# Second attention with scores a head ahead and a third buffer of exponentials; POOL's splits behind the norm

### What does this kernel compute?

```
# L0 feed-forward                      # L1 attention, 16 heads, HEAD_DIM 8
h = silu(gate(h)) * up(h)              q1,k1,q2,k2,v = split(x @ Wqkv)
x = x + gb * down(h)                   A1 = causal_softmax(q1 k1) v ; A2 = causal_softmax(q2 k2) v
                                       diff = A1 - lam * A2 ; diff = diff / rms(diff) * (1 - LAMBDA_INIT)
                                       x = x + ga * (diff @ Wproj)
```

### Which lines change?

In the second attention, TensorE makes the scores of head i+1 in step i, behind the transposes of head i-2; the values of the first batch come before its loop. ScalarE takes the exponentials of a head before it copies the transposed probabilities of the head two before. The exponentials have three buffers in place of two; the third lies where `pt` lies. The projection, and what finishes a batch behind it, come one step later. In the feed-forward POOL loads the next input behind the norm of this one, and then zeroes and splits.

```diff
@@ -141,7 +141,9 @@
         h = sb("h", [P, 2, CC, T], F32R)
         qk = sb("qk", [P, 2, 2, 2, T], F32R)
         v = sb("v", [P, 2, 2, TT, 512], F32R)
-        pt = sb("pt", [P, 2, 2, TT, T], F32R)
+        with nc.sbuf_tensor("pt", [P, 2, 2, TT, T], F32R) as pt:
+            pass
+        pt_f = sb("pt_f", [P, 2048])
         mask_r = sb("mask_r", [P, P], F32R)
         ident_r = sb("ident_r", [P, P], F32R)
         with nc.sbuf_tensor("ot", [P, 4, 2, T], F32R) as ot:
@@ -198,7 +200,12 @@
             return work[:, (512, 768, 1536, 1792)[k % 4]:][:, 0:T]
 
 
-        pc = work[:, 0:1536].rearrange("p (s m n) -> p s m n", s=2, m=2)
+        pc_places = (work[:, 0:768], work[:, 768:1536], pt_f[:, 0:768])
+
+        def pc(i):
+
+            return pc_places[SCORES_IN[i % H1]].rearrange("p (m n) -> p m n", m=2)
+
         v1 = work[:, 1536:2048].rearrange("p (t n) -> p t n", t=TT)
         ptf = raw[:, 2, 0:768].rearrange("p (s n) -> p s n", s=2)
         x_early = spare[:, 0:512].rearrange("p (t n) -> p t n", t=TT)
@@ -549,17 +556,24 @@
                     fetch(j + RING)
 
             zeros = [a[:, n:n + 1024] for a in (q_first, q_second) for n in range(0, 4096, 1024)]
-            for b in range(B):
+            def next_input(b):
+
                 pool.wait_ge(xn_ok, at(xn_ok, B + b))
                 if b == 0:
                     pool.wait_ge(proj_done, at(proj_done, B - 1, H0 - 1))
                 pool.wait_ge(x_store, at(x_store, b + 1, 15))
                 pool.dma_start(x_early, x_steps[B + b + 1]).then_inc(early_in, 16)
-                if b == 0:
-                    pool.wait_ge(raw2_used, NB)
-                    for j in range(RING):
-                        fetch(j)
+
+            next_input(0)
+            pool.wait_ge(raw2_used, NB)
+            for j in range(RING):
+                fetch(j)
+            for b in range(B):
                 rstd_stage(B + b + 1)
+                if b < B - 1:
+                    next_input(b + 1)
+                else:
+                    pool.wait_ge(xn_ok, at(xn_ok, 2 * B))
                 link(nc.gpsimd.memset(zeros[b].bitcast(F32), 0.0))
                 job(b)
             pool.sem_inc(zero_ok, 1)
@@ -751,6 +765,19 @@
             nc.scalar.activation(warm[:, :], mhalf[:, 0:1], ACT.Exp)
 
             def head_step(b, i, cur=True, prev=True, following=True):
+                if cur:
+                    j = scores_before(i)
+                    if j > i - 3 and (j >= 0 or prev):
+                        act.wait_ge(t_full, at(t_full, b, j))
+                    act.wait_ge(e_max, at(e_max, b, i))
+                    for t in range(TT):
+                        keys = (t + 1) * P
+                        for m in range(2):
+                            last = nc.scalar.activation(pc(i)[:, m, t * P:t * P + keys],
+                                                        scores(i, t)[:, m * keys:(m + 1) * keys], ACT.Exp,
+                                                        bias=nmax1[:, i % 2, t, m:m + 1],
+                                                        accum_out=den1[:, i, t, m:m + 1])
+                        last.then_inc(e_exp, 1)
                 n = i - 2
                 if n >= 0 and cur or n < 0 and prev:
                     act.wait_ge(t_full, at(t_full, b, n))
@@ -761,16 +788,6 @@
                     act.wait_ge(av_done, at(av_done, b - 1, H1 - 1))
                     nc.scalar.activation(v1[:, :, :].rearrange("p t n -> p (t n)"), tr_ps[:, :], ACT.Copy
                                          ).then_inc(v1_ok, 1)
-                if cur:
-                    act.wait_ge(e_max, at(e_max, b, i))
...
-                        last.then_inc(e_exp, 1)
                 if i == PREP_AT and cur:
                     prep(b + 2 * B + 1)
                 if following and i in NARROW_AT:
@@ -779,7 +796,7 @@
                     act.wait_ge(dt_full, at(dt_full, b - 1))
                     nc.scalar.activation(dr[:, 0], tr_ps[:, :].rearrange("p (c n) -> p c n", c=CC), ACT.Copy
                                          ).then_inc(dr_hi, 1)
-                if i == DIFF_AT + 2 and prev:
+                if i == DIFF_AT + 3 and prev:
                     finish(b + 2 * B - 1, tr_ps)
 
             for i in range(H1):
@@ -819,7 +836,7 @@
             tail(0, 1, 2)
             for k in range(EK):
                 if k == 3:
-                    tail(*range(3, DIFF_AT + 3))
+                    tail(*range(3, DIFF_AT + 4))
                 chunk(0, k, prev=False)
             with act.Fori(1, B) as b:
                 for k in range(EK):
@@ -1129,8 +1146,8 @@
                     for t in range(TT):
                         lo, hi = t * P, t * P + (t + 1) * P
                         last = nc.vector.scalar_tensor_tensor(
-                            out=pc[:, n % 2, 0, lo:hi], in0=pc[:, n % 2, 1, lo:hi],
-                            scalar=ratio[:, n % 2, t:t + 1], in1=pc[:, n % 2, 0, lo:hi], op0=ALU.mult, op1=ALU.add)
+                            out=pc(n)[:, 0, lo:hi], in0=pc(n)[:, 1, lo:hi],
+                            scalar=ratio[:, n % 2, t:t + 1], in1=pc(n)[:, 0, lo:hi], op0=ALU.mult, op1=ALU.add)
                     last.then_inc(e_diff, 1)
                 for half in range(2):
                     if i == (H1 // 2 + 1, 0)[half] and (cur, prev)[half]:
@@ -1141,7 +1158,7 @@
                     nc.vector.tensor_tensor(dr[:, 1], tr_ps[:, :].rearrange("p (c n) -> p c n", c=CC),
                                             dr[:, 0].bitcast(F32), ALU.subtract
                                             ).then_inc(dr_lo, 1)
-                if i == DIFF_AT + 4 and prev:
+                if i == DIFF_AT + 5 and prev:
                     finish(b + 2 * B - 1, late=True)
                 if i == OUT_AT + 2 and prev:
                     output(b - 1, 1)
@@ -1269,7 +1286,7 @@
             tail(3, 4, 5)
             for k in range(EK):
                 if k == 3:
-                    tail(*range(6, DIFF_AT + 5))
+                    tail(*range(6, DIFF_AT + 6))
                 chunk(0, k, prev=False)
             with dve.Fori(1, B) as b:
                 for k in range(EK):
@@ -1476,31 +1493,44 @@
                 chunk(B, k, cur=False)
 
 
+            def values(b):
+
+                for t in range(TT):
+                    last = three(tr_ps[:, t * C:(t + 1) * C], lambda j, a: h[:, a, j, t * P:(t + 1) * P],
+                                 lambda j, a: WV1[:, a, j, :], CC)
+                last.then_inc(v1_full, 1)
+
+            def score(b, i):
+
+                g = i // 4
+                if i % 8 == 0:
+                    pe.wait_ge(stack_in[i // 8], at(stack_in[i // 8], b, 5 * 16 - 1))
+                for t in (1, 0):
+                    pe.wait_ge(e_exp, at(e_exp, b, 2 * scores_before(i) + 1 if t else 2 * (i - 2)))
+                    keys = (t + 1) * P
+                    for m in range(2):
+                        nc.tensor.matmul(scores(i, t)[:, m * keys:(m + 1) * keys],
+                                         q_stack(i)[:, m * T + t * P:m * T + (t + 1) * P],
+                                         k_all[:, g, m * T:m * T + keys], start=(m == 0), stop=False,
+                                         skip_group_check=True)
+                    masked = scores(i, t)[:, 0:2 * keys].rearrange("p (m n) -> p m n", m=2)[:, :, keys - P:]
+                    last = nc.tensor.matmul(masked, ident_r[:, :], repeat(mask_r[:, :], 1, 2),
+                                            start=False, stop=True, skip_group_check=True)
+                last.then_inc(e_full, 1)
+
             def head_step(b, i, cur=True, prev=True, following=True):
-                if cur:
...
-                    last.then_inc(e_full, 1)
                 n = i - 2
                 if n >= 0 and cur or n < 0 and prev:
                     pe.wait_ge(e_diff, at(e_diff, b, n))
                     pe.wait_ge(t_ok, at(t_ok, b, n - 1))
                     for k, lo in enumerate((0, P, 2 * P)):
-                        last = nc.tensor.transpose(bank[4][:, k * P:(k + 1) * P], pc[:, n % 2, 0, lo:lo + P],
+                        last = nc.tensor.transpose(bank[4][:, k * P:(k + 1) * P], pc(n)[:, 0, lo:lo + P],
                                                    ident[:, :])
                     last.then_inc(t_full, 1)
+                if cur and i + 1 < H1:
+                    score(b, i + 1)
+                elif cur and following:
+                    score(b + 1, 0)
                 n = i - 3
                 if n >= 0 and cur or n < 0 and prev:
                     pe.wait_ge(t_ok, at(t_ok, b, n))
@@ -1517,13 +1547,9 @@
                                      start=True, stop=False)
                     nc.tensor.matmul(y_ps[:, T + o:T + e], ptf[:, n % 2, 2 * P:3 * P], v1[:, 1, o:e],
                                      start=False, stop=True).then_inc(av_done, 1)
-                if i == 0 and cur:
-                    if prev:
```

(19 more changed lines are left out.)

### What did one profiled run look like?

How to read it: one execution, slowest core, us unless ns; L and a number is a source line. 1 busy time by engine, 2 the same in 40 slices (tenths; PEclk the granted TensorE clock), 3 DMA queues, 4 the chain that set the end, 5 groups by cost and what they waited for, 6 DMA issues and landing times.

```text
span 1479.9 us, 30768 instructions
## 1 busy us (share of the span) xinstructions
PE 1318.6 (89%) x10052; PEld 1256.5 (85%) x10052; DVE 1120.7 (76%) x2721; ACT 809.2 (55%) x2584; POOL 384.6 (26%) x305
## 2 busy tenths in 40 slices
PE   5999999999999999997898588888888777999997
PEld 5989999999999999996888577777777776999997
DVE  5778888887878788885667488887888874666665
ACT  4555555555555555554333378876787872333333
POOL 1003424150605142342434123212220223111111
PEclk9999999999999999998999889998999986999999
DMA  6410101010000000012221533334332400000101
GB/s 215 143 53 4 32 0 32 0 32 0 14 18 14 18 14 18 14 56 91 89 68 43 157 114 109 103 96 138 92 105 79 128 16 28 22 21 23 41 21 36
DMA packets 49324, 84.99 MB, mean 57 GB/s; under 512 B 4832, under 2 KB 23824, under 8 KB 49232
## 3 DMA queue, kind: packets, MB, share of 16 engines
q1 hardware_dynamic: 43648, 62.41, 14.2%
q0 software_dynamic: 5488, 22.01, 4.9%
q10 hardware_dynamic: 144, 0.02, 0.0%
HBM read 56.89 MB, written 30.15 MB: 59 GB/s over the span
## 4 chain that ended last, share of the span: by engine, by line
PE 51%; DVE 26%; issue 12%; ACT 5%; POOL 4%; DMA 1%; DVEq 0%; ACTq 0%; POOLq 0%; SPq 0%
PE bank L1304 40%; DVE nmax L1113 6%; DVE work L1131 3%; PE bank L1401 2%; ACT bank L684 2%; DVE work L1001 1%; DVE ratio L1125 1%; PE bank L1488 1%; DVE nmax L976 1%; DVE pt L1011 1%; POOL W L523 1%; DVE h L916 1%; PE bank L1318 1%; PE bank L1493 1%; ACT work L769 1%
## 5 line engine op out<-in xcount | busy, mean ns | idle before, releaser
L1304 PE MATMUL bank<-h,W 128*128 128x256 f32 x3360 | 470.4, 291 | 21.4 <-DVE h L916 15.2
L1304 PEld LDWEIGHTS bank<-h,W 128*128 128x128 f32 x3360 | 429.3, 195 | 26.7 <-issue 22.0
L487 POOL TENSOR_TENSOR raw<-raw 128x660 f32<-128x660 f32 x105 | 173.3, 1651 | 283.0 <-DVE raw L994 279.1
L769 ACT ACTIVATE work<-bank,nmax 128x128 f32<-128x128 f32 (+1 forms) x512 | 209.2, 429 | 39.9 <-DVE nmax L1113 39.7
L1113 DVE TENSOR_REDUCE nmax<-bank 128x2 f32<-128x256 f32 (+1 forms) x256 | 129.7, 548 | 63.0 <-PE bank L1493 62.9
L679 ACT ACTIVATE ot<-bank 128x256 fp32r<-128x256 f32 x128 | 49.4, 386 | 203.5 <-PE bank L1304 203.5
L455 POOL TENSOR_TENSOR rstd<-ve,mhalf 128x2 f32<-128x2 f32 x33 | 24.3, 736 | 493.3 <-DVE ve L892 493.3
L684 ACT ACTIVATE bank<-bank,nmax 128x256 f32<-128x256 f32 x256 | 114.4, 447 | 33.9 <-DVE nmax L976 33.5
L1304 PE MATMUL bank<-qk 128*128 128x256 f32 x768 | 116.3, 288 | 16.1 <-DVE work L1001 16.1
L1304 PE MATMUL bank<-W,h 128*128 128x512 f32 (+1 forms) x480 | 125.0, 384 | 0.0
L1304 PE MATMUL bank<-pt,W 128*128 128x256 f32 x816 | 120.7, 286 | 1.6 <-DVE pt L1239 1.6
(11 more groups left out here) (174 smaller groups left out, 2685.6 us busy)
## 6 DMA issues: line engine op xcount, KB each, us to landing
stack_rows<-qk SPq DMA_DIRECT2D x64, 256.0 KB, 2.9
x_next<-x_steps SPq DMA_DIRECT2D x32, 256.0 KB, 2.9
W<-stack_rows SPq DMA_DIRECT2D x16, 512.0 KB, 4.2
spare<-x_steps POOLq DMA_DIRECT2D x25, 256.0 KB, 3.2
raw<-wqkv SPq DMA_DIRECT2D x12, 512.0 KB, 4.3
x_steps<-xn SPq DMA_DIRECT2D x24, 256.0 KB, 2.1
v<-stack_rows SPq DMA_DIRECT2D x32, 128.0 KB, 4.5
W<-stack_rows SPq DMA_DIRECT2D x32, 128.0 KB, 4.5
```

Of the source, the lines that this page charges most:

```text
L487: nc.gpsimd.tensor_tensor(decoded, decoded, entries(j), ALU.add).then_inc(pchain, 1)
L769: last = nc.scalar.activation(pc[:, i % 2, m, t * P:t * P + keys], scores(i, t)[:, m * keys:(m + 1) * keys], ACT.Exp, bias=nmax1[:, i % 2, ...
L1304: ins = nc.tensor.matmul(ps, w(j, wp), m(j, mp), start=(first and j == 0 and a == 0), stop=(last and j == n - 1 and a == 2), **kw)
```

### How fast was the old version?

| | |
|---|---|
| median of 3 runs | 1475.09 us (1474.37 to 1479.53) |
| the profiled execution | 1481.51 us, span 1479.9 us |
| granted TensorE clock, mean | 0.959 |
| busy share of the span | PE 89%, DVE 76%, ACT 55%, POOL 26% |
| L1113, DVE, maxima of the scores | 256 of 548 ns, idle 63.0 us before them, for L1493 (PE) |
| waits of DVE for L1493, 860 to 1220 us | 49.2 us in all, 32 times, longest 3.9 us |
| waits of PE, 860 to 1220 us | L1501 for DVE L1131 38.9 us, L1515 for DVE L1095 11.1 us, L1304 for DVE L1141 10.9 us (7 times) |

### Faster or slower?

The kernel now needs 2.3% less time.

| | before | after |
|---|---|---|
| median, us | 1477.18 (1474.37 to 1479.53, 4 runs) | 1443.20 (1440.57 to 1445.63, 4 runs) |
| ratio | | 0.977, 95% interval 0.9742 to 0.9798 |
| span of the profiled execution, us | 1479.9 | 1441.9 |
| granted TensorE clock, mean | 0.959 | 0.976 |
| feed-forward, first to last gate product (L1052, now L1069) | 690.8 to 818.5: 127.7 us | 689.0 to 809.9: 120.9 us |

The change made the kernel 34.0 us faster. Between the two profiled executions it is 38.0 us of span: 27.8 in the second attention, 6.8 in the feed-forward, 3.4 in what lies around them.

A forecast was written before the change was run, and what follows sets the result against it. In the second attention VectorE was taken to set the pace, the matmul engine just behind. From 1475 us, 23 for the second attention and 4 for the feed-forward were subtracted, giving 1448 us, range 1432 to 1467.

The forecast's parts named there:

- What VectorE waits for: Second attention: VectorE sets the pace and waits always for score products behind other TensorE jobs, 49.2 us between 860 and 1220.
- The size: Second attention: about 44.8 us per batch instead of 47.7, 2.9 us less, eight times, about 23 us.
- The ring through ScalarE's copy: Second attention: reductions, exponentials, copy, transposes, scores form a new ring, about 4.85 us for two heads, 38.8 per batch.
- The third buffer: Second attention: a third buffer of exponentials prevents a wait for the transposes; no separate time given.
- the later projection takes away a TensorE wait of 1.5 us that lies beside this: Second attention: making the projection later removes a 1.5 us TensorE wait beside the counted gain; no time in the sum.
- The feed-forward: Feed-forward: POOL's work behind the normalised input could give up to 8 x 1.09 = 8.7 us; half counted, 4 us.
- The rival, a slower clock in every batch: Second attention: the new rhythm brings 52.4 us to all eight batches, 38 us back, about 1486 us; slower: chance 0.08.

### Why was the prediction right, and where a step of it missed?

The forecast was 1448 us with a range of 1432 to 1467; the time was 1443.2. **The main cause of the 34 us is that the scores are made a head ahead**: with that part alone on the kernel before it took 1445.9 us, and with that part alone taken out of the changed kernel 1507.3. The other three parts of the attention change (exponentials ahead of the copy, third buffer, later projection) added nothing together: with them, and with POOL's order put back, the kernel took 1446.7 us.

- *What VectorE waits for.* The forecast held that VectorE sets the pace and waits only for score products that stand behind TensorE's extra jobs. The trace bears it out: between 860 and 1220 us that wait fell from 49.2 to 12.3 us.
- *The size.* 2.9 us less per batch of the second attention, 23 us in all, were forecast. The mean of six batches fell from 48.25 to 44.8 us, and the stage by 27.8 us. The clock has a part in this. At a granted clock of 1.00 the one such batch before took 46.18 us and the three after 44.33 to 44.45, about 1.8 us less; at 0.96 it is 47.7 against 44.7, or 45.4 with POOL's feed-forward order put back, 2.3 to 3.0 us less. Over the whole span the clock rose from 0.959 to 0.976; what raised it no run shows. The batch at 1.00 in the kernel before:

```profile
888.01:934.19 46.18, 37.35 (x304) 34.71 (x302) 40.13 (x118) 38.00 (x152) 13.36 (x10) 1.00 0.42 121
```

  In the kernel before, TensorE was busy 1.4 us longer at 0.96 than at 1.00 (38.7 and 37.35 us), and the batch was 1.5 us longer. With the scores ahead alone TensorE's busy time also grew, from 37.57 to 38.67 us, and the batch stayed at 44.17 and 44.16 us. So the scores ahead take this slower TensorE off VectorE's path too.
- *Why not all of the wait came back as time.* In a batch VectorE's wait for scores fell from 6.0 us (at a clock of 0.96) to 0.5 (at 1.00), but the batch shrank by 3.3, while VectorE's busy time rose from 40.1 to 42.2 us with the same operations. The timelines show where: two kinds of scalar_tensor_tensor, the pair that combines the softmaxes and the small one before it, make up 2.1 us of the rise. Before, one of POOL's splits (L523) fell into a VectorE wait of 2.50 us:

```profile
962.55 0.75 DVE L1131 SCALAR_TENSOR_TENSOR work<-work,ratio 128x128 f32<-128x128 f32 x2
...
963.99 1.29 POOL L523 TENSOR_TENSOR W<-raw,W 128x512 fp32r<-128x512 f32 x1
...
966.40 1.02 DVE L1113 TENSOR_REDUCE nmax<-bank 128x2 f32<-128x256 f32 x2 [2.50 <-PE bank L1493]
```

  After, VectorE works at that moment, and its pair of operations takes 2.07 us instead of 0.75, beside the split's subtraction and the cast of the next split; the small one takes 0.95 us instead of 0.22 beside another of POOL's operations:

```profile
943.23 1.06 POOL L616 TENSOR_TENSOR y_t<-y_t,ssum 128x512 f32<-128x512 f32 x1
...
943.36 0.95 DVE L1142 SCALAR_TENSOR_TENSOR ratio<-den,nlam,rden 128x2 f32<-128x2 f32 x1
...
949.27 1.29 POOL L530 TENSOR_TENSOR W<-raw,W 128x512 fp32r<-128x512 f32 x1
949.45 2.07 DVE L1148 SCALAR_TENSOR_TENSOR work<-work,ratio 128x128 f32<-128x128 f32 x2
```

  The Trainium skill, "SBUF — State Buffer", section "Who interferes with whom", says that a VectorE instruction with two SBUF inputs contends with a GpSimd instruction that reads SBUF; the trace agrees, 2.07 us beside the split and 0.75 without. But this is not what holds the batch near 44 us. The first later batch, in which POOL splits nothing, has VectorE busy 40.9 us, 1.3 less, and is only 0.4 us shorter (43.95 us at 0.98, and 43.94 at 1.00 with POOL's feed-forward order put back). With the scores ahead alone the batch is 44.2 us with VectorE busy 42.2 or 40.8. What does hold it there no run shows.
- *The ring through ScalarE's copy* (exponentials, copy, next transposes, scores of two heads later, 38.8 us per batch) was forecast and is there: between 860 and 1180 us TensorE waits 53.3 us for the copy. But it costs little. With the copy ahead of the exponentials again the kernel took 1438.0 us, 5.2 less with overlapping intervals, and a batch 44.4 us instead of 44.8; more than half of the waits moved to VectorE's results. That the forecast batch of 44.8 us is also the measured mean is therefore partly luck: VectorE was busy longer than the 40.1 us it started from, and the batch is about as long without the ring.
- *The third buffer* was forecast to prevent a wait for the transposes. With two buffers the changed kernel took 1466.2 us, 23 us more. It is the new order on ScalarE that needs it: with the scores ahead alone, two buffers were enough.
- **The step that missed: "the later projection takes away a TensorE wait of 1.5 us that lies beside this".** It was given no time in the sum. With the projection, and what finishes a batch behind it, in their old steps the changed kernel took 1451.0 us, 7.8 us more, and a batch 46.0 us instead of 44.8. The intervals of the two ratios just part (0.9800 to 0.9844, against 0.9742 to 0.9798). Of 7.1 us lost over six batches, 6.0 fall into the three in which TensorE waits for the low part of the projection's input (1.4, 2.6 and 0.7 us). The one of them at the same granted clock as in the changed kernel, 1.00, took 45.37 us against 44.45; the other two ran at 0.96 and 0.94 against 1.00. How the 7.8 us divide between that wait, the place of the projection and the clock no run shows. And the step is on the path only beside the other parts of the change: with the scores ahead alone and the projection in its old step a batch took 44.2 us.
- *The feed-forward.* 4 us were forecast, half of TensorE's 8.7 us of waiting for the normalised input. With POOL's order put back the kernel took 1446.7 us, 3.5 more, with overlapping intervals; by the feed-forward batch, 16.1 against 15.4 us, it is 5.7. TensorE's wait of 1.09 us for the normalised input vanished; its wait for the split norm rose from 0.72 to 0.94 us.
- *The rival, a slower clock in every batch* (1486 us), did not come: the granted clock was 0.95 to 1.00 in the batches after, 0.976 over the span against 0.959.

### What carries over to other kernels?

Where an in-order engine makes what the bottleneck needs next behind odd jobs, making it one step ahead moves the odd jobs off the path; that alone was 30 of 34 us here, and a part of it came in batches in which a lower granted clock made these jobs longer. Then follow the new ring, and try each companion of the change by itself: the new order on ScalarE showed no gain over the old one (1443.2 against 1438.0 us), and with two buffers it cost 23 us more. Waits that vanish may have hidden another engine's work: look for what the bottleneck now runs beside.

### What did the runs show of the hardware?

The same pair of VectorE instructions with two SBUF inputs took 0.75 us alone and 2.07 us beside POOL's subtraction of 1.29 us and the cast behind it; a small one took 0.22 us alone and 0.95 us beside a POOL product of 1.06 us. In the feed-forward the normalisation (two tensor_scalar operations) took 1.68 us beside POOL's memset and the cast behind it, and 0.74 us when POOL came after it. A batch of the kernel before took 46.18 us at a granted TensorE clock of 1.00, 47.7 at 0.96 and 52.4 at 0.84; with the scores ahead alone it took 44.2 us at both 1.00 and 0.96.
